# A perceiver layer on one core: the head of the kernel redone, and its loops written out

### What is the reference?

```python
def _L0_xattn_ref(query, key, value, mask, wq, wk, wv, wo, curr_seq_pos):   # 32 query heads, 8 K/V heads, width 128
    q = (query @ wq).reshape(bs, sq, N_Q_HEADS, D_K).transpose((0, 2, 1, 3))
    k = (key @ wk) ...      # repeated over the 4 query heads of its group
    v = (value @ wv) ...
    q = _apply_rope(q, curr_seq_pos)
    k = _apply_rope(k, curr_seq_pos)
    raw = jnp.einsum('bhqd,bhkd->bhqk', q, k) / scale
    attn = jax.nn.softmax(raw + mask[...], axis=-1)
    out = jnp.einsum('bhqk,bhkd->bhqd', attn, v)
    return out.transpose((0, 2, 1, 3)).reshape(bs, sq, N_Q_HEADS * D_V) @ wo

x = x + _L0_xattn_ref(_layernorm(x), ctx_4096, ctx_4096, mask, wq, wk, wv, wo, 0)   # x (2, 64, 1024), ctx (2, 1024, 1024)
x = x + _L0_attn_ref(_layernorm(x))                  # autocorrelation, its 6 largest lags, weighted sum of shifts
x = x + _L0_ffn_ref(_layernorm(x), A, B, Wr)         # top 2 of 4 low-rank experts
```

### Which lines change?

- The ring has 8 slots in place of 6.
- TensorE begins with 8 matmuls on zeros (VectorE clears one block of `pt_hi` for them first); the first K triple starts with its high by high product, which doesn't need a low part.
- x and the identity are loaded behind the eighth unit (before: behind the seventeenth). The K tables are loaded behind `wq` (before: ahead of it), in four halves, and the right half has a semaphore of its own.
- LayerNorm stands behind eleven units on VectorE (before: behind all 20), its inverse root behind twelve on ScalarE.
- The whole Q projection stands ahead of all of V's block 1. On VectorE the rotation of K's block 0 moves behind all of `wq`, and block 1's behind Q's.
- Only the left half of `py` is seeded in the head, between the fourth and the fifth chunk. The right half of x is loaded again into `krot` near the end, and seeded by one matmul ahead of the last output projection.
- All device loops are written out; units are numbered by constants. A memset ahead of each masked maximum in softmax goes (64 in all), and softmax waits for the mask once in a batch.

```diff
-RING = 6
+RING = 8
...
-        self.static, self.slope, self.s = static, slope, s
-        self.slot = static % RING
+        self.n = static + slope * s
+        self.slot = self.n % RING
...
-            for n, kind, j in PROLOGUE:
-                load_pro(n, ctx_u[0, j] if kind == "ctx" else wkv_u[0, j + (WK_U if kind == "wv" else 0)])
-                if n == X_AFTER:
-                    sp.dma_start(soft[:, 0:D], x).then_inc(x_in, 16)
-                    sp.dma_start(ident[:, :], ident_d).then_inc(x_in, 16)
...
+            load_prologue(PROLOGUE[:8])
+            sp.dma_start(soft[:, 0:D], x).then_inc(x_in, 16)
+            sp.dma_start(ident[:, :], ident_d).then_inc(x_in, 16)
+            load_prologue(PROLOGUE[8:])
...
-            with sp.Fori(0, HKV - 2) as s:
+            for s in range(0, HKV - 2):
...
+            sp.wait_ge(k_l, KB * STEPS)
+            sp.dma_start(blk(krot, 0), x[:, UW:2 * UW]).then_inc(x_right_in, 16)
             last = Step(STEPS - 1, STEPS - 1)
...
-            for c in range(CH):
+            pe.wait_ge(warm_set, 1)
+            for i in range(8):
+                nc.tensor.matmul(blk(ps, 0), pt_hi[:, 0:P], blk(pt_hi, 0), start=True, stop=True)
+            first = (blk(wk_hi, 0, P), blk(wk_lo, 0, P), blk(ctx_hi, 0), blk(ctx_lo, 0))
+            pe.wait_ge(unit_hi, 2)
+            nc.tensor.matmul(blk(pk, 0), first[0], first[2], start=True, stop=False)
...
+            for c in range(4):
+                if c > 0:
+                    k_project(0, 0, chunks=(c,), ctx_at=lambda c: first_unit("ctx", c), again=False)
+                v_project(0, 0, first_unit("wv", c // 4) + 1, chunks=(c,), again=False)
+            pe.wait_ge(x_in, 32)
+            nc.tensor.matmul(blk(py, 0), ident[:, :], blk(soft, 0), start=True, stop=False).then_inc(seeded, 1)
+            for c in range(4, 8):
...
-            k_project(0, 1, ctx_at=lambda c: first_unit("ctx", CH + c), again=False)
             pe.wait_ge(x_in, 32)
-            for n in range(2):
-                mm = nc.tensor.matmul(blk(py, n), ident[:, :], blk(soft, n), start=True, stop=False)
-            mm.then_inc(seeded, 1)
             pe.wait_ge(ln_out, 1)
...
-            v_project(0, 1, chunks=range(0, 3), again=False)
+            k_project(0, 1, chunks=range(8), ctx_at=lambda c: first_unit("ctx", CH + c), again=False)
             pe.wait_ge(xt_l, 2)
             q_project(0, lambda j: Unit(FIRST_W + j), again=False)
-            v_project(0, 1, chunks=range(3, 7), again=False)
+            v_project(0, 1, chunks=range(5), again=False)
             q_transposes(0, again=False)
-            v_project(0, 1, chunks=range(7, CH), again=False)
+            v_project(0, 1, chunks=range(5, 8), again=False)
...
+            pe.wait_ge(x_right_in, 16)
+            nc.tensor.matmul(blk(py, 1), ident[:, :], blk(krot, 0), start=False, stop=False)
             last_out_project(s, Step(s, s).w)
...
-                    nc.vector.memset(gate[:, i:i + 1], 0.0)
-                    dve.wait_ge(mask_in, 32 * (batch + 1))
+                    if s % HKV == 0 and i == 0:
+                        dve.wait_ge(mask_in, 32 * (batch + 1))
```

More of the change, by code:

```diff
@@ L231, in load_pro, with load_prologue @@
                 load_unit(Unit(n), src, wait=n >= RING)
+            def load_prologue(units):
+                for n, kind, j in units:
+                    load_pro(n, ctx_u[0, j] if kind == "ctx" else wkv_u[0, j + (WK_U if kind == "wv" else 0)])
             def load_wv(step, head):
@@ L282, in _ @@
             load_mask(1)
-            with sp.Fori(HKV, STEPS - 2) as s:
+            for s in range(HKV, STEPS - 2):
                 step = Step(s, HKV)
@@ L486, in step_0 @@
                 v_transposes(s + 1, 0)
-            with pe.Fori(0, HKV - 2) as s:
+            for s in range(0, HKV - 2):
                 step_0(s, 0)
@@ L505, in step_1 @@
                 v_transposes(s + 1, 0)
-            with pe.Fori(HKV, STEPS - 2) as s:
+            for s in range(HKV, STEPS - 2):
                 step_1(s, HKV)
@@ L606, in unit, with first_units @@
                 nc.scalar.copy(dst, raw_ap(u)).then_inc(unit_hi, 1)
+            def first_units(units):
+                for n, kind, j in units:
+                    unit(Unit(n), blk({"wk": wk_hi, "wv": wv_hi, "ctx": ctx_hi}[kind], j))
             def root(n):
@@ L699, in _ @@
             q_his_0(0, again=False)
+            act.wait_ge(k_rot, 2)
+            nc.scalar.copy(blk(k_hi, 1), blk(krot, 1)).then_inc(k_h, 1)
             vt_copy(0, 1)
@@ L746, in _ @@
             step_act(0, 0, 0, (qproj, 1))
-            with act.Fori(1, HKV - 2) as s:
+            for s in range(1, HKV - 2):
                 step_act(s, 1, 0, (qproj, s + 1))
@@ L751, in _ @@
             step_act(HKV, HKV, 1, (qproj, HKV), True)
-            with act.Fori(HKV + 1, STEPS - 2) as s:
+            for s in range(HKV + 1, STEPS - 2):
                 step_act(s, HKV + 1, 1, (w_used, s - HKV))
@@ L804, in unit, with first_units @@
                 nc.vector.tensor_tensor(blk(lo, at), raw_ap(u), blk(hi, at), ALU.subtract).then_inc(unit_lo, 1)
+            def first_units(units):
+                for n, kind, j in units:
+                    unit(Unit(n), *{"wk": (wk_hi, wk_lo), "wv": (wv_hi, wv_lo), "ctx": (ctx_hi, ctx_lo)}[kind], j)
             def lo(dst_lo, src, hi, done, ready=None):
@@ L921, in o_lo_1 @@
                    (o_h, 2 * (s - HKV) + 2))
+            nc.vector.memset(blk(pt_hi, 0).bitcast(F32), 0.0).then_inc(warm_set, 1)
             nc.vector.memset(ones[:, :], 1.0).then_inc(ones_set, 1)
[L925 to L926 removed]
+            first_units(PROLOGUE[:11])
             dve.wait_ge(x_in, 32)
[L928 to L929 removed]
+            layer_norm_stats(soft[:, 0:D], 1, 1)
+            first_units(PROLOGUE[11:12])
+            layer_norm_rows(soft[:, 0:D], soft[:, D:2 * D], 1)
+            first_units(PROLOGUE[12:])
+            for n in range(2):
+                lo(blk(xt_lo, n), blk(ps, n), blk(xt_hi, n), xt_l, (xt_h, n + 1))
+            for j in range(8):
                 unit(Unit(FIRST_W + j), w_hi, w_lo, j)
@@ L932, in _ @@
             rotate(0, 0, again=False)
-            for n in range(2):
-                lo(blk(xt_lo, n), blk(ps, n), blk(xt_hi, n), xt_l, (xt_h, n + 1))
-            for j in range(2, W_U):
-                unit(Unit(FIRST_W + j), w_hi, w_lo, j)
-            rotate(0, 1)
             dve.wait_ge(qtab_in, 32)
             rotate_q(0)
-            k_los(0)
+            lo(blk(k_lo, 0), blk(krot, 0), blk(k_hi, 0), k_l, (k_h, 1))
+            dve.wait_ge(tab_right_in, 32)
+            rotate(0, 1, again=True)
             q_lo_0(0)
+            lo(blk(k_lo, 1), blk(krot, 1), blk(k_hi, 1), k_l, (k_h, 2))
             for j in range(WK_U):
@@ L990, in step_dve @@
                         unit(Unit(CTX1 + j), ctx_hi, ctx_lo, j)
-            with dve.Fori(0, HKV - 2) as s:
+            for s in range(0, HKV - 2):
                 step_dve(s, 0, 0)
@@ L995, in _ @@
             step_dve(HKV - 1, HKV - 1, 0)
-            with dve.Fori(HKV, STEPS - 2) as s:
+            for s in range(HKV, STEPS - 2):
                 step_dve(s, HKV, 1)
```

61 lines of the change are left out of this document (33 added, 28 removed).

### What does the profiler show before the change?

One profiled execution on the slowest core, in us unless ns is written; L12 is line 12 of the kernel. 1 busy time (PEld: TensorE's weight loads), 2 busy tenths in 40 slices (PEclk: granted clock), 3 DMA queues, 4 the chain that ended last, 5 costly groups with the idle time before them and its releaser, 6 DMA issues.

```text
span 606.4 us, 9149 instructions
## 1 busy us (share of the span) xinstructions
PE 592.1 (98%) x2990; PEld 495.1 (82%) x2991; DVE 422.4 (70%) x886; ACT 276.6 (46%) x517; POOL 0.2 (0%) x4
## 2 busy tenths in 40 slices
PE   6989999999999999999999999999999999999996
PEld 5678888888888888888888888888888888888773
DVE  6798669393965939478795848578484857848665
ACT  6536253352724426263755426263342626334444
POOL 0000000000000000000000000000000000000000
PEclk9999999999999999999999999999999999999999
DMA  8855114051320515024471515113151421312520
GB/s 280 316 160 176 53 49 159 0 173 35 115 92 5 168 35 173 35 74 136 139 209 36 173 36 152 56 53 120 35 173 35 143 65 47 126 35 70 208 71 35
DMA packets 34401, 64.41 MB, mean 106 GB/s; under 512 B 3984, under 2 KB 4368, under 8 KB 34256
## 3 DMA queue, kind: packets, MB, share of 16 engines
q1 hardware_dynamic: 34384, 64.20, 32.9%
HBM read 63.66 MB, written 0.52 MB: 106 GB/s over the span
## 4 chain that ended last, share of the span: by engine, by line
PE 89%; DVE 5%; DMA 3%; issue 1%; ACT 1%; SPq 0%; DVEq 0%; ACTq 0%
PE pa L323 9%; PE pa L321 9%; PE pa L322 9%; PE pk L323 8%; PE pk L322 8%; PE pk L321 8%; PE ps L321 7%; PE ps L323 7%; PE ps L322 7%; PE pa L406 4%; PE py L321 2%; PE py L323 2%; PE py L322 2%; PE pa L356 2%; DMA raw<-ctx_u_dram 2%
## 5 line engine op out<-in xcount | busy, mean ns | idle before, releaser
L321 PE MATMUL pk<-ctx_hi,wk_lo 128*128 128x512 f32 x256 | 103.1, 403 | 5.3 <-DVE ctx_lo L804 5.3
L891 DVE CUSTOM_DVE_ANT_0 soft<-ps,maskt 128x512 f32<-128x512 f32 x64 | 43.7, 686 | 83.2 <-PE pa L356 72.9
L321 PE MATMUL pa<-ctx_hi,wv_lo 128*128 128x512 f32 x256 | 101.0, 395 | 0.0
L323 PE MATMUL pk<-ctx_hi,wk_hi 128*128 128x512 f32 x256 | 100.5, 392 | 0.0
L322 PE MATMUL pk<-ctx_lo,wk_hi 128*128 128x512 f32 x256 | 100.4, 392 | 0.0
L322 PE MATMUL pa<-ctx_lo,wv_hi 128*128 128x512 f32 x256 | 100.2, 392 | 0.0
L323 PE MATMUL pa<-ctx_hi,wv_hi 128*128 128x512 f32 x256 | 100.1, 391 | 0.0
L804 DVE TENSOR_TENSOR w_lo<-raw,w_hi 128x512 fp32r<-128x512 f32 x128 | 79.8, 682 | 0.2
L606 ACT CAST w_hi<-raw 128x512 fp32r<-128x512 f32 x128 | 72.8, 621 | 6.4 <-DMA raw<-wq_u_dram 3.3
L626 ACT COPY soft<-pa 128x512 f32<-128x512 f32 x32 | 18.7, 584 | 121.7 <-PE pa L323 121.6
L321 PEld LDWEIGHTS pk<-ctx_hi,wk_lo 128*128 128x128 f32 x256 | 48.4, 189 | 14.8 <-DVE ctx_lo L804 5.3
(11 more groups left out here) (148 smaller groups left out, 973.5 us busy)
## 6 DMA issues: line engine op xcount, KB each, us to landing
raw<-wkv_u_dram SPq DMA_DIRECT2D x64, 256.0 KB, 3.6
raw<-wq_u_dram SPq DMA_DIRECT2D x64, 256.0 KB, 3.5
raw<-wo_u_dram SPq DMA_DIRECT2D x64, 256.0 KB, 3.5
raw<-ctx_u_dram SPq DMA_DIRECT2D x32, 256.0 KB, 3.9
maskt<-mask_dram SPq DMA_DIRECT2D x4, 256.0 KB, 5.5
q<-tab_f_dram SPq DMA_DIRECT2D x1, 1024.0 KB, 4.8
inverse<-tab_i_dram SPq DMA_DIRECT2D x1, 514.0 KB, 5.7
soft<-x_dram SPq DMA_DIRECT2D x1, 512.0 KB, 4.1
```

Source lines behind the costliest of these rows:

```text
L321: nc.tensor.matmul(acc, st_lo, mv_hi, start=first, stop=False)
L323: return nc.tensor.matmul(acc, st_hi, mv_hi, start=False, stop=last)
L891: nc.vector.tensor_tensor_reduce(out=blk(soft, i), in0=blk(ps, i % 2), in1=blk(maskt, i % 2), scale=1.0, scalar=LOWEST, op0=ALU.add, op1=A ...
```

### How fast was the old version?

| | us |
|---|---|
| median of 3 runs | 608.32 |
| profiled execution | 608.23 |
| its span | 606.4 |
| TensorE busy | 592.1 (98%) |
| weight loads busy | 495.1 (82%) |
| VectorE busy | 422.4 (70%) |
| ScalarE busy | 276.6 (46%) |
| DMA | 64.41 MB, mean 106 GB/s |

### What did the forecast say?

TensorE was taken as busy throughout the steps, VectorE's row as ending the head; 3.3 us from the head plus 0.3 from the ring, 3.6, took 608.23 to 604.6, median 604.7, range 603.1 to 606.5.

### Did it help?

The edit saved 0.58% of the run time.

Five runs of the changed kernel gave 604.16, 605.17, 605.30, 606.47 and 607.06 us, median 605.30; the kernel before, beside it on the same chip, 608.52 (607.87 to 609.70). The ratio is 0.9942 [0.9923, 0.9960]: faster by 3.2 us (0.6%); the median lies 0.6 above the 604.7 predicted. So this profile tells what can go wrong in the head; what usually happens was read from the runs further down.

A forecast was written before the change was run, and what follows sets the result against it.

The forecast's parts named there:

- The bound: Head: VectorE's unbroken row behind LayerNorm sets the end, from 18.2 to q_lo at 37.6 us.
- The row of `wq`: Head, VectorE: 8 units of `wq` take 4.8 us and end at 29.0.
- The tables: Head: wait for rotation tables loaded behind `wq`; lower bound 0, upper 1.0, taken as 0.5 us.
- The start: TensorE's first matmuls: real work from about 4.9, clock up near 6.5 us; none of this gain arrives at step 0.
- rival 3: Head: zeros do not raise the clock, V ends 0.3 us behind q_lo, 605.0 us; chance 0.06.
- The ring, 0.3: Steps: eight slots remove the stop at 59.90 us, gaining 0.3; 0 elsewhere from 60 to 560.
- the head's 3.3: Head: K's first triple of step 1 at 40.2 in place of 44.00, 3.8, less 0.5 for tables.
- Given back at `wk`, 0.6: Into step 0: K's triple waits for wk's low parts, 2.6 us behind the scores, before 2.01; 0.6 lost.
- The loops, 0: Steps: writing out the loops gains 0, within 0.1 us a step either way, 1.2 over 12 steps.
- rival 5: Steps: straight code stalls sequencers at 12 former turns; at 0.6 us each 7.2 lost, 611.9 us; chance 0.07.
- The right seed, 0: Tail: seeding x's right half ahead of the last output projection costs 0, at worst 0.2 us (0.94 if x late).

The follow-up runs named there:

- e13: Kernel before with its loops written out and eight load slots in place of six, nothing else: 605.92 us, ratio 0.9946.
- e1: The changed kernel again, unchanged, for a second profile and five more rounds: 605.00 us, ratio 0.9926.
- e2: Changed kernel with the Q tables loaded ahead of the K tables, both still behind `wq`: 606.17 us, ratio 0.9946.
- e3: Changed kernel with the Q tables and left halves of the K tables loaded between the last context unit and `wq`: 604.60 us, ratio 0.9918.
- e4: Changed kernel with seven of V's eight chunks ahead of Q's transposes in place of five: 605.86 us, ratio 0.9943.
- e10: Changed kernel without the 8 matmuls on zeros and the memset ahead of them: 606.16 us, ratio 0.9963.
- e11: Changed kernel with the table order of e3 and six more matmuls on zeros behind the first K triple: 604.46 us, ratio 0.9929.
- e12: Changed kernel with x loaded behind the seventeenth unit again, LayerNorm, transposes and seed behind all 20: 607.83 us, ratio 0.9973.
- e14: Changed kernel with both halves of x seeded in the head, no second load of x: 606.55 us, ratio 0.9958.
- e15: Changed kernel with ScalarE casting the transposed x behind all 20 units: 605.12 us, ratio 0.9932.
- e16: Changed kernel with the edits of e11 and e15 together: 605.02 us, ratio 0.9933.
- e9: Kernel before with all its loops written out and nothing else: 609.52 us, ratio 1.0010.

### Why was the prediction right, and where it wasn't?

The profiles allow a check that the single experiments don't. Start of `q_lo` on VectorE, start of K's triple of step 1 on TensorE, device time of the same execution, and the time less the second column (us):

| profile | `q_lo` | K's triple | time | rest |
|---|---|---|---|---|
| before | 41.42 | 44.00 | 608.23 | 564.23 |
| e13 | 39.50 | 41.99 | 605.64 | 563.65 |
| after | 39.87 | 43.48 | 607.06 | 563.58 |
| e1 | 40.40 | 43.52 | 607.08 | 563.56 |
| e2 | 38.73 | 41.85 | 605.41 | 563.56 |
| e3 | 39.69 | 42.81 | 606.43 | 563.62 |
| e4 | 38.75 | 41.87 | 605.50 | 563.63 |
| e10 | 38.86 | 41.98 | 605.68 | 563.70 |
| e11 | 37.61 | 40.73 | 604.30 | 563.57 |
| e12 | 41.61 | 44.73 | 608.32 | 563.59 |
| e14 | 38.89 | 42.01 | 605.62 | 563.61 |
| e15 | 38.75 | 41.87 | 605.46 | 563.59 |
| e16 | 38.90 | 42.02 | 605.64 | 563.62 |

With eight slots all that follows K's triple takes 563.6 to 563.7 us whatever the head was, so the differences between these profiles are made in the head. In the new order K's triple comes 3.12 behind `q_lo` in every profile but the first (3.61). By this the changed kernel's median, 605.30, belongs to a K triple near 41.7, an estimate; the prediction had 40.7. So a usual execution loses about 1 us of the head's predicted gain, and the profiled one 2.8.

- *The bound.* VectorE's row behind LayerNorm sets the end of the head: right (e4 and the table), and each of its times up to the start of `wq` within 0.2 us. The row of `wq` was 0.5 longer than summed in the first profile; in e4 and e11 it took the predicted 4.8 to 4.9.
- *The tables, taken at 0.5 with 1.0 as the most.* The mis-sized term: 2.1 in the profiled execution, 1.0 to 1.6 in e1, e4, e14 and e15, 2.1 in e2. It was the landing times that were wrong, for the issues came sooner than summed: sink's left half was issued at 24.12 (25.9 in the sum) and took 5.8 (4.1), sinq at 26.56 (27.7) and took 7.9 (5.1). The bound came from landing times with six slots. In the old order with eight slots sinq took 7.0 (e13), so the deeper ring by itself lengthens it. I had reasoned that the queue was shorter, but it is fuller just there: the hole at 16 to 20 us pushes `wq`, tables, mask and the next units into one full stretch.
- *What comes behind the wait.* Not in the sum at all: behind the stop of 2.2 us the clock was half for 3 us. The scores started 1.27 behind `q_lo`, where it is 0.47 in e1, e3, e4 and e11: 0.8 more. At K's triple 0.5 of that is left (3.61 against 3.12). So of the profile's 2.8 at K's triple the tables have 1.6, the longer row 0.5, the clock 0.5; some 0.2 is spread over smaller differences.
- *The start.* The first real matmul came at 5.03 (4.9 predicted). The pitch of 0.23 began at 5.3 in e1 and 5.5 in e3, near 7.0 in e4, and in the first profile between 5.9 and 8.2: about the 6.5 predicted. That nothing of the start arrives at step 0 was wrong, and so was rival 3's way of pricing it: through the transposes and ScalarE's queue a slow clock there breaks VectorE's row for 1.7 to 2.05 us (e1, e10). `wv_lo` was done at 7.8 to 8.0 in three profiles (after, e1, e3) and at 6.3 to 7.3 in the other new ones, where I had 6.5 throughout; in e1 and e3 the clock fell behind the stop that this makes (1.9 us), in the first profile, behind 1.56, it did not.
- *The ring, 0.3.* As a price of the stop at 59.90 right (0.37); that it brings nothing elsewhere in the steps was not (0.14 at step 6). And the same edit gives 2.0 in the head (e13). I had credited the head's 3.3 to the new order as a whole. With the ring alone K's triple of step 1 starts at 41.99, in the new order at 41.87 (e4), 43.48 or 43.52 (after, e1, each the longest of its runs): the reordering brings next to nothing beyond the ring, up to 1.3 with both mends (e11, 40.73). By the ratios, 0.9946 [0.9927, 0.9966] for the ring and 0.9942 and 0.9926 for all of it, no difference is shown.
- *Given back at `wk`, 0.6.* Right: 2.65 from the scores to the K triple in e11, 2.01 before.
- *The loops, 0.* Right, 1.0010 [0.9995, 1.0025]. The rule of the Trainium skill, "Runtime: NRT & Kernel Launch", "Instruction fetch mechanics", by which a taken branch to a target outside the fetched window costs a fetch, shows no gain here; whether a turn's start lay outside it no run shows. Nor does rival 5's stall exist.
- *The right seed, 0.* Right for the tail (1.20 us before and after).
- *The kernel before.* I took its 608.3 as one state of affairs. Part of its executions have the falling clock of e9, and the wait behind which it came is shorter with the ring (e13). That adds to the measured gain, by how much depends on how many of the runs beside it have it: 3.2 us here, 4.7 beside e1 (609.68 to 605.00), where 8 of 11 had a mean clock of 0.997 or less. So the total came out near for partly wrong reasons: the tables and the clock cost more than the sum had, and against that stood gains that it didn't have, the old kernel's own loss and the ring in the steps (0.5 in place of 0.3). One reading of its page was off as well: of the 40 slices the third, from 30 to 45 us, stands at 8 tenths of TensorE busy and not at 9; it holds the wait ahead of Q.

Open: what decides whether the clock falls behind a stop of 1.9 to 2.3 us (it did in the after, e1, e3, e9 and e12 profiles, it didn't in the earlier trace rows's nor e4's); whether the right seed's place is worth anything; and what the new order would give with six slots, which was not run, so that the reordering has no price by itself.

### What carries over to other kernels?

Price a deeper ring by itself, in the phase that is bound by loads: two more slots in the old order gave as much as the slots and all the reordering together. When a chain is brought forward, price its last small loads by their landing time in a full queue, not by the times of the old order, and follow each stop of TensorE beyond its own length: into the clock, and through the in-order queue of the engine that waits for it. Two delays in one head can hide each other; take both away before either is called harmless.

### What did the runs show of the hardware?

A 64 KB load landed 7.9 us after its issue where it stood behind eight 256 KB units and five tables, with the mask and the next units behind it, and 2.9 when issued ahead of `wq` (e3). Eight loads in flight moved 372 GB/s where six moved 296. Matmuls on zeros raise the clock as others do: eight of them from 1.45 us, and the pitch of 0.23 begins between 5.3 (e1) and about 7.0 us (e4), where without them it was 0.43 up to 12.2 us (e10). A stop of 2.0 us was followed by half the clock for 3 us in one execution (e9) and by nothing in another (the kernel before).
